# Weight bounds from ScalarE sums, earlier modulation loads, earlier slots at the first stage border, and planar down weights in an adaLN block

## The edit

Six things are changed. The bound of the q, k and v weights is now the sum of the magnitudes of a row (ScalarE, `Abs` with an accumulator) in place of the largest magnitude (VectorE). The two modulation pieces of the first layer norm are loaded ahead of the key weights, and their steps go ahead of those of the key weights on VectorE and TensorE. The statistics of group 0 come from VectorE's batch-norm instructions in place of ScalarE sums. The transposes of group 0 in the last part of stage A, and the ScalarE steps behind them, sit one slot earlier. The z sum of group 2, its copy and its reciprocal sit earlier in the first part of stage B. In the last part of stage B VectorE copies the looked-up down weights from interleaved high and low halves into two planes, which the down matmuls then read.

```diff
+        look_buf = sb("look_buf", [P, len(LOOK_BUFS), GROUP], U32)
+        down_p = [p.bitcast(F16).rearrange("p (h n) -> p h n", h=2)
+                  for p in [look_buf[:, 0]] + [w_ffn[:, (GU + j) * GROUP:(GU + j + 1) * GROUP] for j in range(FC - 1)]]
...
-        look_buf = sb("look_buf", [P, len(LOOK_BUFS), GROUP], U32)
...
-        maxed, reduced, amax_done, dve_step, pool_step, h1_ready, v_ready, q_ready, obga_ready, w_split, h2_ready = sems(
-            "maxed reduced amax_done dve_step pool_step h1_ready v_ready q_ready obga_ready w_split h2_ready")
+        mod_maxed, mod_reduced, maxed, reduced, amax_done, dve_step, pool_step, h1_ready, v_ready, q_ready, obga_ready, w_split, h2_ready = sems(
+            "mod_maxed mod_reduced maxed reduced amax_done dve_step pool_step h1_ready v_ready q_ready obga_ready w_split h2_ready")
...
-        look, wide_done, gu_ready, down_ready = sems("look wide_done gu_ready down_ready")
+        look, wide_done, gu_ready, unpacked, down_ready = sems("look wide_done gu_ready unpacked down_ready")
...
-        N_K, N_H1, N_V, N_Q, N_H2, N_M0, N_M1 = range(1, 8)
+        N_K, N_V, N_Q, N_M0, N_M1 = range(1, 6)
+        N_H1, N_H2 = 1, 2
...
             sp.dma_start(xg[:, 0], xv[0]).then_inc(x_in[0], 16)
-            sp.dma_start(raw[0], chunked(kwT)).then_inc(raw_in[0], 16)
             load_mod(1)
             load_mod(0)
+            sp.dma_start(raw[0], chunked(kwT)).then_inc(raw_in[0], 16)
...
+                if n == 0:
+                    wait_apart(pool, stats_done, 4)
+                    pool.tensor_scalar(ve, mv[:, :, 1], 1.0, LN_EPS, ALU.mult, ALU.add).then_inc(ve_done, 1)
+                    pool.wait_ge(ve_done, 1)
+                    pool.tensor_tensor(rstd, ve, half, ALU.pow).then_inc(rstd_done, 1)
+                    pool.tensor_scalar(nmr, mv[:, :, 0], -1.0, 0.0, ALU.mult, ALU.add).then_inc(nmr_done, 1)
+                    pool.wait_ge(rstd_done, 1)
+                    pool.wait_ge(nmr_done, 3)
+                    pool.tensor_tensor(nmr, nmr, rstd, ALU.mult).then_inc(nmr_done, 1)
+                    wait_apart(pool, nmr_done, 4)
+                    return
...
+            def w_bound(i, n):
+                act.wait_ge(raw_in[i], 16)
+                act.activation(flat(whi[:, i]), flat(raw[i]), ACT.Abs, accum_out=c1(C_MAX + n)).then_inc(maxed, 1)
...
-            x_sums(0, 0)
-            x_squares(0, 0)
             for t in range(TILES):
                 xn_a(0, 0, t)
+            w_bound(0, S_K)
+            w_bound(1, S_V)
             act.wait_ge(h1_ready, 1)
             for c in range(KC):
                 h_a(0, 0, c)
+            w_bound(2, S_Q)
...
-            stage_a(7, 1, False, {6: [lambda: qs_all(1)], 9: [lambda: h_b(0, 0), lambda: h_b(0, 1)], 10: [lambda: h_b(0, 2)], 11: [lambda: h_b(0, 3)]})
+            stage_a(7, 1, False, {6: [lambda: qs_all(1)], 8: [lambda: h_b(0, 0), lambda: h_b(0, 1)], 9: [lambda: h_b(0, 2)], 10: [lambda: h_b(0, 3)]})
...
-                              6: [lambda: den(2)], 7: [lambda: h_b(1, 0), lambda: qn_hi(2, 0), lambda: qn_hi(2, 1)], 8: [lambda: h_b(1, 2), lambda: h_b(1, 3)]}
+                              5: [lambda: den(2)], 7: [lambda: h_b(1, 0), lambda: qn_hi(2, 0), lambda: qn_hi(2, 1)], 8: [lambda: h_b(1, 2), lambda: h_b(1, 3)]}
...
-                amax(n, count, bank[6][:, 0:P])
+                amax(n, count, bank[6 + i % 2][:, 0:P])
...
+            def stats_0():
+                dve.wait_ge(x_in[0], 16)
+                for t in range(TILES):
+                    dve.bn_stats(stats[:, t], xg[:, 0, t]).then_inc(stats_raw, 1)
+                for t in range(TILES):
+                    wait_apart(dve, stats_raw, t + 1)
+                    dve.bn_aggr(mv[:, t], stats[:, t]).then_inc(stats_done, 1)
...
-                dve.tensor_reduce(c1(C_MAX + n)[0:rows], mod_row[i][0:rows], AX.X, ALU.max, apply_absolute_value=True).then_inc(maxed, 1)
+                dve.tensor_reduce(c1(C_MAX + n)[0:rows], mod_row[i][0:rows], AX.X, ALU.max, apply_absolute_value=True).then_inc(mod_maxed, 1)
...
-                amax(n, count, cols[:, KC * rows:(KC + 1) * rows])
+                dve.wait_ge(mod_reduced, count)
+                link(dve.tensor_reduce(c1(C_AMAX + n), cols[:, KC * rows:(KC + 1) * rows], AX.X, ALU.max))
...
-            dve.wait_ge(raw_in[0], 16)
-            absmax(raw[0], S_K)
-            weight(0, S_K, N_K, C_INV_K)
+            stats_0()
             dve.wait_ge(consts, 1)
             mod_rows(0, S_H1)
             mod_scale(0, S_H1, N_H1)
+            dve.sem_inc(h1_ready, 1)
+            dve.wait_ge(raw_in[0], 16)
+            weight(0, S_K, N_K, C_INV_K)
...
-            dve.sem_inc(h1_ready, 1)
...
-            absmax(raw[1], S_V)
...
-            dve.wait_ge(raw_in[2], 16)
-            absmax(raw[2], S_Q)
...
+            dve.wait_ge(raw_in[2], 16)
...
+            def unpack(j):
+                m = rows_of(j)
+                if j:
+                    dve.wait_ge(unpacked, j)
+                dve.tensor_copy(down_p[j][0:m], down_w[0:m, j].rearrange("p n h -> p h n")).then_inc(unpacked, 1)
+                if j == FC - 1:
+                    dve.wait_ge(unpacked, FC)
+                    dve.sem_inc(down_ready, 1)
...
-                             4: [lambda: x1_tile(1, 1, 2)], 6: [lambda: rec(2)]}
+                             4: [lambda: x1_tile(1, 1, 2)], 5: [lambda: rec(2)]}
...
-                    looked(UNITS[-1], down_ready)
+                    dve.wait_ge(look, len(UNITS) * STEPS)
...
-                            1: [lambda: m_cut(1, 2), lambda: m_cut(1, 3), lambda: dve.sem_inc(m_ready, 1)]} if s == 2 else {})
+                            1: [lambda: m_cut(1, 2), lambda: m_cut(1, 3), lambda: dve.sem_inc(m_ready, 1)]} if s == 2 else
+                        {j: [lambda j=j: unpack(j)] for j in range(FC)} if s == GROUPS - 1 else {})
...
-                all_max(count, n, bank[MCOL_BANK[i]][:, KC * rows:(KC + 1) * rows], rows)
+                pe.wait_ge(mod_maxed, count)
+                pe.matmul(bank[MCOL_BANK[i]][:, KC * rows:(KC + 1) * rows], c1(C_MAX + n)[0:rows].to_broadcast([rows, P]),
+                          ident[0:rows, 0:rows], start=True, stop=True).then_inc(mod_reduced, 1)
...
-            pe.wait_ge(pool_step, 2)
-            all_max(N_K, S_K, bank[6][:, 0:P])
             pe.wait_ge(rep_done, 2)
             mod_rows(0, 1, 0)
+            pe.wait_ge(pool_step, 2)
+            mod_turn(0)
+            mod_max(0, N_H1, S_H1)
             xT_a(0, 0, 0)
             xT_a(0, 0, 1)
-            mod_turn(0)
-            mod_max(0, N_H1, S_H1)
+            all_max(N_K, S_K, bank[6][:, 0:P])
             xT_a(0, 0, 2)
-            all_max(N_V, S_V, bank[6][:, 0:P])
+            all_max(N_V, S_V, bank[7][:, 0:P])
...
-                                  9: [lambda: t_piece(0, 0), lambda: t_piece(0, 1)], 10: [lambda: t_piece(0, 2), lambda: t_piece(0, 3)]})
+                                  8: [lambda: t_piece(0, 0), lambda: t_piece(0, 1)], 9: [lambda: t_piece(0, 2), lambda: t_piece(0, 3)]})
...
-                    pairs.append(((rows[:, 0], rows[:, 1]), (down_w[0:m, j, :, 0], down_w[0:m, j, :, 1])))
+                    pairs.append(((rows[:, 0], rows[:, 1]), (down_p[j][0:m, 0], down_p[j][0:m, 1])))
...
-                              5: [lambda: o_piece(1, 3)], 7: [lambda: t_piece(1, 0)], 8: [lambda: t_piece(1, 2), lambda: t_piece(1, 3)]}
+                              5: [lambda: z_sum(2), lambda: o_piece(1, 3)], 7: [lambda: t_piece(1, 0)], 8: [lambda: t_piece(1, 2), lambda: t_piece(1, 3)]}
...
-                              5: [lambda: z_sum(2)], 6: [lambda: z_spread(2, 0), lambda: z_spread(2, 1)],
+                              6: [lambda: z_spread(2, 0), lambda: z_spread(2, 1)],
```

## The computation

```python
x = L0_attn_hidden_states                       # (2, 2048, 512) float32
mod = (_silu(L0_c) @ L0_wmod).reshape(2, 6, 1, -1)
sa, ca, ga, sb, cb, gb = (mod[:, i] for i in range(6))
ga = (2 * (ga >= 0) - 1) * jnp.maximum(jnp.abs(ga), 0.25)        # gb alike
h = _layernorm(x) * (1 + ca) + sa
q, k, v = (heads(h @ w.T + b) for each of q, k, v)               # 16 heads of 32
qp, kp = elu(q) + 1, elu(k) + 1
kv = einsum('bhsd,bhse->bhde', kp, v)
z = einsum('bhsd,bhd->bhs', qp, kp.sum(axis=2))
x = x + ga * ((einsum('bhsd,bhde->bhse', qp, kv) / (z + EPS)) @ o_w.T + o_b)
h = _layernorm(x) * (1 + cb) + sb
gate, up = h @ lut[gate_idx].T, h @ lut[up_idx].T                # 1376 x 512 indices into 16 values
x = x + gb * ((silu(gate) * up) @ lut[down_idx].T)
```

## The kernel as it stood

| what | value |
|---|---|
| median time of three runs | 1230.01 us |
| time of the profiled execution | 1222.22 us |
| its span in the profile | 1220.4 us |
| TensorE matmuls busy | 1156.1 us (95%) |
| VectorE busy | 724.5 us (59%) |
| ScalarE busy | 435.5 us (36%) |
| GpSimd busy | 365.7 us (30%) |
| down-projection matmuls, lines 1140 to 1142 | 3 x 352, about 387 ns each |
| gate and up matmuls with full tiles, lines 1140 to 1142 | 3 x 528 (h with w_ffn), about 383 ns each |

### One profiled run, no edit

One profiled execution on the slowest core, in us unless ns is written; L12 is line 12 of the kernel. 1 busy time (PEld: TensorE's weight loads), 2 busy tenths in 40 slices (PEclk: granted clock), 3 DMA queues, 4 the chain that ended last, 5 costly groups with the idle time before them and its releaser, 6 DMA issues.

```text
span 1220.4 us, 14218 instructions
## 1 busy us (share of the span) xinstructions
PE 1156.1 (95%) x5462; PEld 542.4 (44%) x5462; DVE 724.5 (59%) x1029; ACT 435.5 (36%) x737; POOL 365.7 (30%) x336
## 2 busy tenths in 40 slices
PE   3889999999898988999999999999999999999998
PEld 1345555554444433444444444444444444444443
DVE  5996999986465669888776989967311101100000
ACT  4456777675825323142422424314142200000000
POOL 3201111001205336373632635637142211111111
PEclk8899999999999989999999999999999999999999
DMA  9902220222021631221311313221121324444441
GB/s 322 289 10 70 83 104 31 74 70 104 1 69 70 216 110 61 104 70 65 112 50 70 110 40 108 76 104 47 65 86 50 145 99 162 168 165 168 170 148 58
DMA packets 52229, 125.79 MB, mean 103 GB/s; under 512 B 5216, under 2 KB 15456, under 8 KB 47040
## 3 DMA queue, kind: packets, MB, share of 16 engines
q1 hardware_dynamic: 52160, 124.87, 29.5%
HBM read 77.15 MB, written 47.71 MB: 102 GB/s over the span
## 4 chain that ended last, share of the span: by engine, by line
PE 73%; DVE 14%; issue 5%; ACT 4%; POOL 1%; DMA 1%; POOLq 0%; SPq 0%; DVEq 0%; ACTq 0%
PE bank L1140 23%; PE bank L1141 22%; PE bank L1142 22%; DVE look_buf L911 3%; PE bank L1148 2%; DVE w_ffn L911 2%; PE bank L1279 1%; PE bank L1202 1%; DVE arena L908 1%; DVE shared L831 1%; DMA xg<-in_x 1%; ACT shared L626 1%; DVE shared L930 1%; DVE look_buf L908 1%; ACT h L594 1%
## 5 line engine op out<-in xcount | busy, mean ns | idle before, releaser
L1140 PE MATMUL bank<-h,w_ffn 128*128 128x512 f16 (+1 forms) x528 | 202.4, 383 | 6.9 <-POOL h L527 6.9
L1141 PE MATMUL bank<-h,w_ffn 128*128 128x512 f16 (+1 forms) x528 | 202.1, 383 | 0.0
L1142 PE MATMUL bank<-h,w_ffn 128*128 128x512 f16 (+1 forms) x528 | 201.9, 382 | 0.0
L550 POOL TENSOR_TENSOR shared<-hid_f,shared 128x512 f16<-128x512 f32 (+1 forms) x88 | 111.4, 1266 | 299.7 <-ACT shared L737 299.7
L1074 DVE SCALAR_TENSOR_TENSOR hid_f<-bank,sc,shared 128x512 f32<-128x512 f32 (+1 forms) x88 | 65.8, 748 | 148.6 <-PE bank L1142 102.5
L737 ACT ACTIVATE shared<-hid_f 128x512 f16<-128x512 f32 (+1 forms) x88 | 55.5, 630 | 271.0 <-DVE hid_f L1074 271.0
L1081 DVE SCALAR_TENSOR_TENSOR shared<-bank,sc,gb_row 128x512 f32<-128x512 f32 x32 | 24.0, 751 | 215.6 <-PE bank L1142 215.6
L1140 PE MATMUL bank<-w_ffn 128*128 128x512 f16 (+1 forms) x352 | 136.3, 387 | 0.9 <-DVE hid_f L1074 0.9
L1141 PE MATMUL bank<-w_ffn 128*128 128x512 f16 (+1 forms) x352 | 136.2, 387 | 0.0
L1142 PE MATMUL bank<-w_ffn 128*128 128x512 f16 (+1 forms) x352 | 136.2, 387 | 0.0
L1140 PE MATMUL bank<-arena,h 128*128 128x512 f16 x256 | 98.2, 384 | 6.4 <-POOL h L497 3.0
(11 more groups left out here) (193 smaller groups left out, 1963.2 us busy)
## 6 DMA issues: line engine op xcount, KB each, us to landing
hid_dram<-shared SPq DMA_DIRECT2D x80, 256.0 KB, 2.0
w_ffn<-hid_dram SPq DMA_DIRECT2D x8, 2560.0 KB, 9.6
xg<-in_x SPq DMA_DIRECT2D x16, 1024.0 KB, 7.2
qp_dram<-qp SPq DMA_DIRECT2D x8, 1024.0 KB, 4.9
x_dram<-xg SPq DMA_DIRECT2D x8, 1024.0 KB, 4.2
xg<-x_dram SPq DMA_DIRECT2D x8, 1024.0 KB, 4.9
out<-xg SPq DMA_DIRECT2D x7, 1024.0 KB, 11.0
qp<-qp_dram SPq DMA_DIRECT2D x6, 1024.0 KB, 5.2
```

The source lines that it names most:

```text
L550: pool.tensor_tensor(hid[0:m, e % HIDS, 1], hid_f[0:m, e % 2], hid[0:m, e % HIDS, 0], ALU.subtract).then_inc(hid_done, 1)
L1140: pe.matmul(dst, a_hi, b_hi, start=first, stop=False)
L1141: pe.matmul(dst, a_hi, b_lo, start=False, stop=False)
L1142: last = pe.matmul(dst, a_lo, b_hi, start=False, stop=end)
```

## A guess before measuring

The prediction took TensorE to bound the kernel and summed 11 (planes) - 1 (last copy) + 4 (reciprocal) + 1.5 (border) + 4 (start) = 19.5 us less, so 1210.5 us, range 1203 to 1220.

## Measured

Change in run time: -1.0%.

| what | before | after |
|---|---|---|
| median time | 1229.22 us (four runs, 1228.37 to 1230.09) | 1213.32 us (four runs, 1213.21 to 1218.85) |
| ratio of the times, 95% interval | | 0.9899 (0.9871 to 0.9926) |
| profiled execution | 1222.22 us, granted clock 0.985 | 1213.21 us, granted clock 0.982 |
| span | 1220.4 us | 1211.2 us |
| first gate matmul of stage B | 389.46 us | 393.24 us |

The kernel is faster: by 9 to 16 us of 1229 by the interval. The two profiled executions differ by 9.2 us only. Executions of one and the same kernel differ in the mean clock that TensorE is granted: in the runs beside the experiments the kernel before took 1222.0 to 1222.1 us at a mean clock of 0.987, 1226.6 to 1228.5 us at 0.983 and 1230.5 to 1231.9 us at 0.979. At 0.982 to 0.983, the clock of three of the four runs after, it took 1226.6 to 1228.5 us; there the change is worth 13 to 15 us.

A forecast was written before the change was run, and what follows sets the result against it.

The forecast's parts named there:

- Planes give back 0.010 us on each of 1056 matmuls, 11 us.: Down phase: if interleaving causes the wider matmul spacing, streaming planes saves 0.010 us on each of 1056 matmuls, 11 us.
- The last copy costs 1 us ahead of the first down matmul.: End of stage B: the last copy stands between the last product and the first down matmul, plus 1 us.
- The wait of 4.16 us for group 2's reciprocal ends; 4 us, since later waits take some back.: Stage B: work before group 2's reciprocal moves about one slot up; 4 us less, clock included.
- The earlier transposes at the border of stage A take 1.5 us off.: Border of stage A: TensorE's 4.72 us wait for GpSimd's h, one slot earlier, shrinks by 1.5 us.
- h starts 3.5 us earlier and the start gains 4 us.: Start: modulation first, maxima off VectorE; group 0's h 3.5 us earlier, q split 4 to 5 us earlier: 4 us.
- The slower end, by copies that delay the last products and lookups that starve: Down spacing stays, copies delay products 3 us, starved lookups cost 5 us beyond the start's gain: about 1236 us, chance 0.04.

## Afterwards

### Why the prediction was right, and where it was not

The prediction was 1210.5 us, with a range of 1203 to 1220; the measured median is 1213.3 us against 1229.2 before. The range held because its largest term, more than half of the gain, was right; the terms that missed by a microsecond or more all missed on the same side, so none made up for another. The main cause is the one that was put first: the down matmuls stream weights in planes. From the first to the last of the 1056 down matmuls the trace has 238.41 us before and 227.83 us after, 0.2260 and 0.2160 us each, 10.6 us in all, at a granted clock of 1.00 in both.

- *Planes give back 0.010 us on each of 1056 matmuls, 11 us.* Right, and shown: with the planes alone the kernel was 10.9 us faster (ratio 0.9911), and reading the same bytes as contiguous halves without any copy gave the same 227.85 us. The gate and up matmuls hold interleaved weights as the stationary operand and take 0.216 us each: there the interleaving costs nothing. The Trainium skill, "TensorE: Matmul & The Clock Gate", section "Wait — 56ns, not 53.3ns?", gives 215.7 ns for 512 columns; the 0.2160 us of the planes agree, the 0.2260 us of the interleaved halves do not. The Trainium skill, "SBUF — State Buffer", section "Door 1: The DMA port swizzle", says that bf16 elements, two bytes wide as these are, can be read at a stride of up to 8 for free; here a step of two elements costs 4.6%, and the measurement decides.
- *The last copy costs 1 us ahead of the first down matmul.* Right in kind: 0.7 us (the wait went from 0.90 to 1.60 us, the copy takes 0.68). With two copies to a slot, so that none stands behind the last product, the wait was 0.90 us again.
- *The wait of 4.16 us for group 2's reciprocal ends; 4 us, since later waits take some back.* Right: made alone, it shortened the way from the first gate to the first down matmul by 4.1 us (587.52 to 583.44). In the whole change that way went to 585.13 us, 0.7 of it for the copy: 3.1 us. Over all the traces the way is 587.5 to 589.2 us with the old slots and 583.4 to 584.6 with the new ones. The give-back is seen: the second half of the matmuls that spread the reciprocal over the heads now waits 2.3 us for VectorE, which it did not before.
- *The earlier transposes at the border of stage A take 1.5 us off.* Wrong, and in sign. The step that failed is that VectorE's last lookup and q sum would end as early as before, leaving 1.2 us to win. GpSimd, done sooner with h, started its next work, four additions of 128x512 each, on top of them: a copy of 0.73 us took 1.64, a sum of 0.68 us took 1.74, and TensorE's wait grew from 4.72 to 6.08 us. Held back until the last lookup, the additions leave the copy at 0.73 us and the wait at 4.26 us: 1.8 us of the wait is theirs. That only 0.5 us was left to win has another cause: the earlier ScalarE steps stand ahead of the q steps, and VectorE, which waits for these, ended its last lookup 1.3 us later even so. With this part alone the kernel's ratio to the kernel before was 1.0024 (1.0002 to 1.0046), at a lower clock in most runs, so the longer wait is shown and its price in time is not. The Trainium skill, "SBUF — State Buffer", section "Who interferes with whom", says that a VectorE instruction with two SBUF inputs contends with a GpSimd one that reads SBUF; these rows agree.
- *h starts 3.5 us earlier and the start gains 4 us.* Half right: h started 2.0 us earlier, the split of q's weights ended 1.9 us earlier (41.16 instead of 43.06 us; 4 to 5 us had been forecast), and TensorE was 1.8 us ahead in the profiled pair, 2.5 us with this part alone (2.1 us by its median, ratio 0.998). Over five executions with each start the lead was 0.6 us on the mean, and two of the five with the new start were 0.7 us behind the mean of the old ones: their clock fell to 1.2 GHz (granted clock 0.51 from 45 to 52 us) behind the wait for the first key sum. The step that failed took the modulation products at their old speed. With the loads in the new order 14 of them took 6.17 us, 0.44 us each, and the trace has the full clock granted only from 18.5 us on, near their end; in the kernel before they took 4.00 us, with the full clock from 16.8 us on, behind the first few. Ahead of them TensorE had done two matmuls and paused. With 28 matmuls of the identity ahead they took 3.62 us and h came 2.7 us earlier still, but the time stayed the same (ratio 0.9901 against 0.9899): of the 3.0 us that TensorE had gained at 80 us, a longer wait for VectorE (3.9 instead of 2.5 us) took 1.4, and the rest was gone by 252 us, behind one more stretch at 1.2 GHz than in the trace of the kernel after. The two halves of this part need each other: with VectorE's maxima left in place, the new order of the start put TensorE 6.8 us behind the kernel before. Which of the load order and the statistics on VectorE brought h forward was not tried apart.
- *The slower end, by copies that delay the last products and lookups that starve*, did not come: the distance fell, and the copies fit the idle VectorE. Its 1236 us do not follow from its terms: 1230 us with 3 and 5 us more is 1238, or 1232.5 with the gains at the reciprocal and the border kept.

The terms as measured in the profiled pair: 10.6 - 0.7 + 3.1 - 1.4 + 1.8 = 13.4 us (12.2 us with the mean lead of 0.6 us for the start). The pair as a whole differs by 9.2 us: the other 4.2 us were lost in stage A between 300 and 350 us, where TensorE was granted 0.90 in the kernel after and 1.00 in the kernel before; the kernel with the planes alone, whose stage A is the old one, lost 4.4 us there against the kernel before. Runs at a granted clock of 0.982 to 0.983 differ by 13 to 15 us, the interval says 9 to 16 us. By these terms the forecast gain of 19.5 us was 6 us too large, for the border (2.9 us), the start (2.2 us) and the reciprocal's new wait (about 1 us). How much of the difference between single medians is clock stays open to about 3 us.

### What to carry to other kernels

A moving operand in interleaved halves cost 0.010 us per matmul of 512 columns, and a copy into planes of 0.68 us per 128x1024 tile cost TensorE nothing on an engine that had time, but for the last one, which stood in its way. Each tile served 96 matmuls here; where the copy stands in the way, it takes some 68 to pay for it (an estimate, 0.68 over 0.010 us). The same interleaving in the stationary operand cost nothing. Before a wait is shortened by doing a step earlier, look at what stands behind that step on its own engine, at what the engine that it releases does next, and with whom that one will then run at the same time. And where executions of one kernel differ by 10 us through the clock, read waits and distances in the trace, and compare times at equal granted clock.

### What the runs showed of the hardware that was not expected

- The granted clock differs between executions of one kernel on one core: the kernel before took from 1222.0 us (0.987) to 1231.9 us (0.979). Identical instructions with an identical wait of 4.72 us reached stage B at 389.46 us in one execution and at 393.73 us in another, with stretches at 1.2 GHz from 310 and from 348 us in the second alone (granted clock 0.66 from 310 to 320 us and 0.89 from 340 to 350 us, against 1.00).
- A predicated copy of 128x512 words on VectorE takes 0.73 us, and 1.64 us beside additions on GpSimd; the four additions take 4.94 us alone and 6.73 us beside it. Both sides pay.
- The sum of magnitudes of 128x2048 values takes 1.91 us and 0.19 us for the accumulator on ScalarE, less than VectorE's maximum over the same tile (2.29 us).
